# Cross attention: query projection over two tiles in three fp32r terms, keys' sum on GpSimd

**Profiler page.** The page is one execution under the profiler, slowest core; times in us unless marked ns, Lnnn a source line. Parts: engine busy times, 40 slices in busy tenths (PEclk is TensorE's granted clock), DMA queues, the critical chain, the costliest instruction groups (busy, mean ns, idle before and its releaser), DMA issues. The chain is left out here.

```text
span 1188.3 us, 31293 instructions
## 1 busy us (share of the span) xinstructions
PE 1148.1 (97%) x10592; PEld 965.7 (81%) x10592; DVE 890.0 (75%) x1997; ACT 585.2 (49%) x1784; POOL 626.6 (53%) x766
## 2 busy tenths in 40 slices
PE   6999999999999999999998899999999999999998
PEld 6868878888788888888875678878888887799998
DVE  5466878778787787877876787877778879676774
ACT  3444444444444454444544466766667666722221
POOL 0277656656566665566665575545455456612221
PEclk9999999999999999999998899999999999999999
DMA  9512111121111211112121300000000000000000
GB/s 351 192 54 73 55 56 53 53 72 53 54 53 53 72 53 54 53 53 59 53 67 54 143 1 2 2 2 1 1 2 2 1 1 2 2 10 10 18 18 19
DMA packets 26535, 57.23 MB, mean 48 GB/s; under 512 B 3136, under 2 KB 7616, under 8 KB 24768
## 3 DMA queue, kind: packets, MB, share of 16 engines
q1 hardware_dynamic: 26432, 55.96, 14.4%
HBM read 53.86 MB, written 2.10 MB: 47 GB/s over the span
## 5 line engine op out<-in xcount | busy, mean ns | idle before, releaser
L808 PE MATMUL ps<-rounded 128*128 128x256 f32 (+1 forms) x992 | 292.2, 295 | 5.3 <-issue 2.3
L809 PE MATMUL ps<-rounded 128*128 128x256 f32 (+1 forms) x992 | 282.5, 285 | 0.0
L810 PE MATMUL ps<-rounded 128*128 128x256 f32 (+1 forms) x992 | 282.5, 285 | 0.0
L513 POOL TENSOR_TENSOR words<-words 128x384 f32<-128x384 f32 x128 | 132.2, 1033 | 218.2 <-DVE words L1234 217.4
L653 ACT ACTIVATE words<-ps,words 128x257 f32<-128x257 f32 x256 | 119.5, 472 | 210.6 <-DVE words L1217 210.6
L870 PEld LDWEIGHTS ps<-words 128*128 128x128 f32 x1536 | 183.5, 192 | 42.5 <-issue 32.9
L808 PEld LDWEIGHTS ps<-rounded 128*128 128x128 f32 x992 | 186.9, 188 | 33.5 <-issue 30.2
L870 PE MATMUL ps<-words 128*128 (+1 forms) x1536 | 209.9, 285 | 0.0
L810 PEld LDWEIGHTS ps<-rounded 128*128 128x128 f32 x992 | 187.5, 189 | 1.5
L809 PEld LDWEIGHTS ps<-rounded 128*128 128x128 f32 x992 | 187.3, 189 | 1.4
L743 ACT COPY words<-ps 32x256 f32<-32x256 f32 x256 | 93.0, 363 | 58.9 <-PE ps L1020 56.6
(11 more groups left out here) (111 smaller groups left out, 2309.8 us busy)
## 6 DMA issues: line engine op xcount, KB each, us to landing
words<-in_kvT SPq DMA_DIRECT2D x64, 257.0 KB, 2.7
words<-in_kvn SPq DMA_DIRECT2D x64, 256.0 KB, 2.9
words<-in_pairs SPq DMA_DIRECT2D x8, 1024.0 KB, 7.3
words<-in_x SPq DMA_DIRECT2D x2, 1024.0 KB, 9.5
words<-in_qS SPq DMA_DIRECT2D x1, 2048.0 KB, 9.9
words<-in_gu SPq DMA_DIRECT2D x2, 1024.0 KB, 9.4
words<-in_oS SPq DMA_DIRECT2D x1, 2048.0 KB, 7.8
out<-words SPq DMA_DIRECT2D x8, 256.0 KB, 2.1
```

Of the source, the lines that this page charges most:

```text
L513: nc.gpsimd.tensor_tensor(m1[:, i], m1[:, i], m2[:, i], ALU.add).then_inc(rope_added, 1)
L808: nc.tensor.matmul(o, wh, xh, start=first and j == 0, stop=False)
L809: nc.tensor.matmul(o, wh, xl, start=False, stop=False)
L810: ins = nc.tensor.matmul(o, wl, xh, start=False, stop=last and j == n - 1)
```

**Old kernel.**

| | us |
|---|---|
| median of three runs | 1190.99 |
| profiled execution, its own time | 1190.07 |
| span of its trace | 1188.3 |
| TensorE busy, of the span | 1148.1 |
| VectorE, ScalarE, GpSimd busy, of the span | 890.0, 585.2, 626.6 |
| 300 to 500 us (cross attention): TensorE busy | 197.18 |
| 300 to 500 us: VectorE, ScalarE, GpSimd busy | 157.09, 91.71, 122.55 |
| 600 to 640 us (its last tile): TensorE busy | 37.21 |
| 640 to 700 us (into self attention): TensorE busy | 49.71 |

**Reference program.**

```python
# x: 64 batches x 32 queries x 256; ctx_512: 64 batches x 257 keys x 64; all float32
x = x + xattn(layernorm(x), ctx_512)   # 16 heads; the stage that the change touches
x = x + attn(layernorm(x))             # 32 heads, 8 groups, causal
x = x + ffn(layernorm(x))              # gate, up, silu, down

def xattn(hidden_q, kv_c):
    q_hk = (hidden_q @ Wq.T).reshape(Bv, Sv, H, K)
    q_big = einsum('bshk,hkq->bshq', q_hk, w_kc_q)
    q_big = rope(q_big)                       # 192 wide
    kv_r = rope(kv_c)                         # 64 wide
    q_r = einsum('bshq,hqr->bhsr', q_big, W_qr)
    k_r = einsum('bld,hdr->bhlr', kv_r, W_kr)
    attn = softmax(einsum('bhsr,bhlr->bhsl', q_r, k_r))
    ctx_c = einsum('bhsl,bld->bhsd', attn, kv_r)
    ctx_lat = einsum('bhsd,hkd->bhsk', ctx_c, w_kc_kv)
    return ctx_lat @ Wo.T
```

**Modification.** The projection now covers two tiles (256 tokens) at once. `A` and the normalized input are held as a rounded part and a remainder, and the product is made of three fp32r terms with 256 columns; an even step projects one 128-row part of the pair, an odd step the other two. So the first two tiles are projected before the loop, and the last two tiles have no projection. The cosine and sine products, the sums and the product by `SM` work on 256 tokens, the latter once in two steps. VectorE takes the remainders of `A` while the weights are folded; ScalarE and GpSimd split the input. The keys' sum goes from VectorE to GpSimd. The norm's small operations become `tensor_scalar`. The weights of self attention are loaded and split in the last two tiles (before: in the first tile and, for the remainders, the last), and keys and rows have loads and semaphores of their own. Cut to the core:

```diff
-        A = carve(KD, XP, CH * P)
+        A = [rplace(a0, KD, XP, CH * P), rplace(ARENA, KD, XP, CH * P)]
+        top[0] += KD * XP * CH * P
...
+        WQS = place(a0, KD, SG, 2 * P)
...
-            return ps[:, i, 0:CH * P]
+            return ps[:, 1, :] if i else ps[:, 0, 0:FT]
 
         def SC(t, p):
 
-            return ps[:, 0:2, 0:L] if is_tile(t, NT - 1) and p % 2 else ps[:, 2:4, 0:L]
+            late = is_tile(t, NT - 1) or is_tile(t, NT - 2)
+            return ps[:, 0:2, 0:L] if late and p % 2 else ps[:, 2:4, 0:L]
         TR = ps[:, 4:6, 0:(LC + 1) * P]
-        QT = ps[:, 6, :]
+        QT = ps[:, 6, 0:FT]
+        OPX = ps[:, 6, FT:FT + D]
...
+            sp.wait_ge(qb_done, XP * NT)
             sp.dma_start(WQS, a["qS"]).then_inc(ld_s, 16)
...
+            def keys_sum(batch, slot):
+
+                pool.wait_ge(kv_mul, batch + 1)
+                nc.gpsimd.tensor_tensor(KT[:, slot], kraw[:, slot % 2, 0], kraw[:, slot % 2, 1],
+                                        ALU.add).then_inc(kz_roped, 1)
...
+            def split_x_lo(d, par):
+
+                pool.wait_ge(x_hi, d + 1)
+                nc.gpsimd.tensor_tensor(hU[par][:, 1], hnT[:, :, bass.ds(d * FT, FT)], hU[par][:, 0],
+                                        ALU.subtract).then_inc(x_lo, 1)
...
+                        pool.wait_ge(rope_mul, n + 17)
+                        cols = slice(FT, CH * FT) if i else slice(0, FT)
+                        nc.gpsimd.tensor_tensor(m1[:, u, cols], m1[:, u, cols], m2[:, cols], ALU.add).then_inc(rope_added, 1)
...
+                if has_a and p % 2 == 0 and not (is_tile(t, NT - 1) and p >= 4):
+                    at_least(pool, sc_done, n - 1)
+                    keys_sum(4 * t + p // 2 + 2, (p // 2 + 2) % 4)
...
+                if is_tile(t, NT - 2) and p in (1, 5, 7):
+                    if p == 1:
+                        pool.wait_ge(qt_done, 64)
+                    if p == 5:
                         pool.wait_ge(ld_s, 16)
-                    nc.gpsimd.tensor_copy(w_part(0, p - 1), w_raw(p - 1)).then_inc(w_hi, 1)
+                    for k in {1: (0, 1), 5: (2, 3), 7: (4, 5)}[p]:
+                        nc.gpsimd.tensor_copy(w_part(0, k), w_raw(k)).then_inc(w_hi, 1)
...
+            def split_x_hi(d, par):
+
+                nc.scalar.copy(hU[par][:, 0], hnT[:, :, bass.ds(d * FT, FT)]).then_inc(x_hi, 1)
...
+                if i and (has_q or is_tile(t, NT - 2) and p == 1) and not (is_tile(t, -2) and p == 1):
+
+                    act.wait_ge(qt_done, 4 * t + (p - 1) // 2 + 8)
+                    nc.scalar.copy(q_part(p, tp), QT.rearrange("p (b s) -> p b s", b=2 * BT)).then_inc(q_ready, 1)
...
+                    j = 4 * (tp % 2) + p // 2
+                    at_least(pe, rope_mul, n + 15)
+                    if isinstance(t, int) and t < 0:
+
+                        if i == 0:
+                            pe.wait_ge(fold_evac, 4 * j + 4)
+                            pe.wait_ge(fold_lo, 2 * j + 2)
+                            pe.wait_ge(x_lo, 1)
+                    elif tp % 2 == 0 and p == 0:
+                        pe.wait_ge(x_lo, d + 2)
+                    x = hU[1 - tp // 2]
+                    for c in (1, 2) if i else (0,):
                         cols = slice(c * P, (c + 1) * P)
-                        for kc in range(KD):
-                            last = nc.tensor.matmul(QB(i)[:, cols], A[:, kc, p, cols], hnT[:, kc, tok],
-                                                    start=kc == 0, stop=kc == KD - 1)
-                if has_q:
+                        last = product(QB(i)[:, (c - i) * FT:(c - i + 1) * FT],
+                                       [(A[0][:, kc, j, cols], A[1][:, kc, j, cols]) for kc in range(KD)],
+                                       [(x[:, 0, kc], x[:, 1, kc]) for kc in range(KD)])
                     last.then_inc(qb_done, 1)
...
+                if i == 0 and (has_q or is_tile(t, NT - 2) and p == 0) and not (is_tile(t, -2) and p == 0):
+
+                    j = (4 * (tp % 2) + p // 2 + 7) % 8
+                    pe.wait_ge(rope_added, n + 16)
+                    at_least(pe, q_ready, 4 * t + p // 2 + 7)
+                    if p == 2 and has_prev:
+                        pe.wait_ge(op_evac, t)
+                    for c, e in ((0, 0), (1, 1), (2, 0), (2, 1)):
+                        last = nc.tensor.matmul(QT[64 * e:64 * e + 64], SM[:, j, c, 64 * e:64 * e + 64],
+                                                m1[:, 1 - p // 2 % 2, c * FT:(c + 1) * FT], start=c < 2, stop=c == 2)
+                    last.then_inc(qt_done, 1)
...
-                    nc.vector.scalar_tensor_tensor(corr[:, 0], rstd[:, 0], rstd[:, 0], nhalf[:, 0], ALU.mult,
-                                                   ALU.mult).then_inc(ln_step, 1)
+                    nc.vector.tensor_scalar(corr[:, 0], rstd[:, 0], rstd[:, 0], nhalf[:, 0], ALU.mult,
+                                            ALU.mult).then_inc(ln_step, 1)
...
-                    nc.vector.scalar_tensor_tensor(rstd[:, 0], corr[:, 0], 1.5, rstd[:, 0], ALU.add,
-                                                   ALU.mult).then_inc(ln_step, 1)
+                    nc.vector.tensor_scalar(rstd[:, 0], corr[:, 0], 1.5, rstd[:, 0], ALU.add,
+                                            ALU.mult).then_inc(ln_step, 1)
...
+                    wide, deep = (v.rearrange("p (k two) -> p two k", two=2) for v in (hn[:, half], row))
+                    nc.vector.tensor_scalar(wide, deep, mv[:, 0, 0:1], rstd[:, 0], ALU.subtract,
...
+            def fold_rest(p):
+                for kc in range(KD):
+                    dve.wait_ge(fold_evac, 4 * p + kc + 1)
+                    nc.vector.tensor_tensor(A[1][:, kc, p, :], fold_out(4 * p + kc, CH * P), A[0][:, kc, p, :],
+                                            ALU.subtract).then_inc(fold_lo, 1)
+
+            fold_rest(0)
...
-                    r1v = m1[:, i].rearrange("p (c b s) -> p c b s", c=CH, b=BT)
-                    r2v = m2[:, i].rearrange("p (c b s) -> p c b s", c=CH, b=BT)
-                    cos = XCOS.unsqueeze(2).to_broadcast([P, CH, BT, 32])
-                    sin = XSIN.unsqueeze(2).to_broadcast([P, CH, BT, 32])
+                    dve.wait_ge(qb_done, n + 17)
+                    at_least(dve, rope_added, n + 15)
+                    u = p // 2 % 2
+                    if i == 0:
+                        at_least(dve, qt_done, 4 * t + p // 2 + 7)
+                    cols, cs, m = (slice(FT, CH * FT), slice(1, CH), CH - 1) if i else (slice(0, FT), slice(0, 1), 1)
+                    q, r1v, r2v = (v.rearrange("p (c b s) -> p c b s", c=m, b=2 * BT)
+                                   for v in (QB(i), m1[:, u, cols], m2[:, cols]))
+                    cos = XCOS[:, cs].unsqueeze(2).to_broadcast([P, m, 2 * BT, 32])
+                    sin = XSIN[:, cs].unsqueeze(2).to_broadcast([P, m, 2 * BT, 32])
                     nc.vector.tensor_tensor(r1v, q, cos, ALU.mult)
                     nc.vector.tensor_tensor(r2v[0:64], q[64:128], sin[0:64], ALU.mult)
...
-                if next_keys:
-                    keys_sum(batch, slot)
+                if p == 2 and (is_tile(t, NT - 2) or is_tile(t, NT - 1)):
+                    for k in (0, 1) if t == NT - 2 else (4, 5):
+                        w_rest(k)
+                if is_tile(t, NT - 2) and p > 5:
+                    w_rest(p - 4)
```

More of the change, by code:

```diff
@@ L175, in perceiver @@
         kvn = carve(BT, LC + 2, 64)
[L176 to L179, removed]
+        KT = place(ARENA + 6144, BT, L)
+        xq = place(ARENA + 7184, 2, 2, 2 * BT, P)
+        rsp = place(ARENA + 11280, 2, P)
+        m1 = place(ARENA + 11536, 2, CH * FT)
+        m2 = place(ARENA + 13072, CH * FT)
+        WQS = place(a0, KD, SG, 2 * P)
         rq = place(s0, 2, 2, 4 * P)
@@ L260, in perceiver @@
         ld_o = sem("ld_o")
-        ld_kv = [sem(f"ld_kv{i}") for i in range(2)]
+        ld_kr = [sem(f"ld_kr{i}") for i in range(2)]
+        ld_nr = [sem(f"ld_nr{i}") for i in range(2)]
         ld_s = sem("ld_s")
@@ L274, in perceiver @@
         fold_evac = sem("fold_evac")
+        fold_lo = sem("fold_lo")
+        x_hi = sem("x_hi")
+        x_lo = sem("x_lo")
         kz_roped = sem("kz_roped")
@@ L354, in raw, with q_part, x_item, pre_units @@
             return out
-        def q_part(q, p, par):
-            pp = (p + 7) % 8
-            return q[:, 1 - par if p else par, pp // 4, :, 32 * (pp % 4):32 * (pp % 4) + 32]
-        def x_tiles(eng, step):
[L364 to L367, removed]
+        def q_part(p, tp):
+            j = (4 * (tp % 2) + (p - 1) // 2 + 7) % 8
+            par = tp // 2 if tp % 2 == 0 and p == 1 else 1 - tp // 2
+            return xq[:, par, j // 4, :, 32 * (j % 4):32 * (j % 4) + 32]
+        def x_item(p):
+            return 2 * (p // 4) + p % 2, p % 4 // 2
+        def pre_units(step, first, end):
+            for j in range(first, end):
+                for i in range(2):
```

(138 more changed lines are left out.)

48 lines of the change are left out of this document (12 added, 36 removed).

**Outcome.** Change in run time: -2.6%.

The changed kernel takes 1160.58 us (median of four, 1159.17 to 1161.53) against 1191.22 us before (1190.73 to 1192.08) in the same runs: a ratio of 0.9742, with a 95% interval of 0.9726 to 0.9757, or 30.6 us less. The profiled execution took 1159.17 us.

What follows compares the result with a forecast made beforehand. The prediction took TensorE to bound the kernel where the change acts: 49 us less projection, against about 8 us of costs and a few us of waits, gave 1153 us, range 1137 to 1172 us.

Steps and rivals of the forecast that it cites:

- TensorE sets the pace and waits for almost nothing: Cross attention's loop, 200 us from 300 us on: TensorE busy for 197 us, VectorE for 157 us, GpSimd for 123 us.
- 0.38 us less projection a step, 49 us in all: Query projection on TensorE: 1.44 us a step falls to about 1.06 us, saving 49 us over 128 steps.
- The norm's operations get shorter and VectorE is relieved: VectorE: the norm's small operations of 0.46 us should shorten, the keys' sum (1.06 us every second step) leaves; no gain stated.
- Costs of about 8 us, and a few for waits: Folding subtractions, input splits, second end tile without projection, later weights: about 8 us; short loop waits: a few us more.
- GpSimd as the new pace, the way to the other side: Loop: rope products and GpSimd's additions come too late, each step waits 0.4 us or more; about 1197 us; slower 0.05.

**Why the prediction came close, and why its sum was wrong.**

The main cause of the 30.6 us is double: TensorE needs 34 us less for the query projection, and the norm's small operations on VectorE no longer wait for GpSimd, which by itself made the kernel before 13.9 us faster (1177.30 us). Against the kernel with the norm alone, new waits of TensorE take some 19 us back. The prediction of 1153 us, in a range of 1137 to 1172 us, held the 1160.58 us, but in part by luck, by two errors that nearly cancel: the projection's gain was put 15 us too high, and the norm's part was given no price (13.9 us). A third, waits put too low, leaves most of the 7.6 us between forecast and result.

The following sums are ours, from TensorE's timelines: the distance from one start to the next, less the idle time shown, is put down to the line; the wait for the first weights is left out.

| cross attention with folding, us | before | norm alone | all but the three terms | changed |
|---|---|---|---|---|
| query projection | 188.7 | 188.7 | 182.4 | 154.5 |
| all other work | 443.6 | 439.4 | 435.8 | 434.7 |
| idle, ahead of the loop | 3.9 | 5.0 | 7.7 | 9.7 |
| idle, in the loop | 6.6 | 1.7 | 10.6 | 13.0 |
| idle, in the tiles without projection | 5.8 | 5.6 | 8.8 | 8.9 |

"All but the three terms" is the changed kernel with its projection in fp32 again, over two tiles.

Point by point:

- **TensorE sets the pace and waits for almost nothing: half right.** The projection did matter: with it alone back in fp32 the changed kernel took 1184.96 us, 24.4 us more. But the kernel before was not free of waits. With nothing but the norm's operations replaced it took 1177.30 us. Busy time of 197 in 200 us hid this, since records of matmuls overlap and a short gap lies under the modelled end of the one before: where the transpose of the reciprocals (line 900 of the kernel before) waited for VectorE, the distance to the instruction ahead of it was 0.59 us against 0.11 us with the norm replaced, and the trace called 0.32 us of that idle.

- **0.38 us less projection a step, 49 us in all: the mis-sized term.** It measured 0.27 us a step: 2.35 us for two steps after (1.54 and 0.81 us) against 2.88 us before, 34 us in all. The prediction took the pace inside a running sequence, 0.35 us for three products, and multiplied. Each burst's first product takes 0.22 us instead of 0.12 us, and there are two bursts in two steps; that accounts for 0.20 of the 0.23 us by which two steps exceed eighteen products at 0.118 us. The trace before had the sign: the sequence that the pace was read from began at 799.41 us, and its second product at 799.63 us. The wider columns brought little: six fp32 products over two tiles take 2.80 us.

- **The norm's operations get shorter and VectorE is relieved: named, but not priced.** It is worth 13.9 us alone, and 25.8 us on top of the rest of the change (with the norm undone the changed kernel took 1186.42 us, only 4.8 us below the kernel before). Between the two profiled executions, with the norm alone and before, 8.1 us of the difference lie in cross attention and 4.0 us behind it, where the granted clock had fallen in the kernel before (the last point). The mean of 0.46 us of an operation on 128x1 elements was the sign. Such an operation took 0.16 to 0.24 us at the median, and 0.93 and 1.08 us, twice in every tile, where it met one of GpSimd's products; each of these ended within 0.02 us of the product's end. With one input the two small operations take 0.27 and 0.21 us, whatever GpSimd does. The Trainium skill, "SBUF — State Buffer", section "Who interferes with whom", states that a VectorE instruction with two SBUF inputs contends with a GpSimd instruction that reads SBUF. The trace agrees: in the changed kernel with the old norm such an operation, begun at 506.73 us, lasted 0.99 us, to the end of GpSimd's product at 507.71 us. The norm's spread view of the last operation is no part of the gain: contiguous, the kernel took 1160.71 us.

- **Why the norm is worth more in the changed kernel.** TensorE now comes to the norm's transposes before the norm is done, so that the norm's last operation became a wait of 0.7 us a tile, 9.4 us in the loop. The shorter projection is the smaller part of this: with the projection back in fp32 the wait is still 7.3 us, so most of it comes with the rest of the change, the new layout of the steps among it; what in it does this was not tried. With the old norm the wait is 1.4 to 1.8 us, and behind one of these waits the granted clock was 0.66 between 511 and 516 us, a mean over its two levels of 1.2 and 2.4 GHz. Against the changed kernel the old norm cost 12.5 us of idle time and 11.1 us of slower work.

- **Costs of about 8 us, and a few for waits: too low.** Against the kernel with the norm alone, idle time grew by 19.3 us (12.3 to 31.6 us in the table): 4.7 us ahead of the loop, where TensorE waits for the first rows and for GpSimd's additions, 11.3 us in the loop, and 3.3 us in the two tiles without projection. With the projection back in fp32 14.8 of the 19.3 us are already there, so they are a price of the rest of the change more than of the shorter projection. In the loop the norm makes 9.4 us and one wait of 2.6 us where the program's loop over four tiles turns most of the rest. With the norm's transposes one step later the kernel took 1156.43 us, 4.1 us less, and 5.6 us of waits for VectorE's scaling of the context appeared: the wait in front covered half of another.

- **GpSimd as the new pace, the way to the other side: did not happen.** In the loop TensorE never waited for the additions; it did so for 3.1 us ahead of it. The keys' sum back on VectorE cost 5.6 us, about half of it in one wait of 3.5 us instead of 0.6 us at the second step of the first tile.

- The stages behind cross attention took 530.5 instead of 533.8 us, though their instructions are the same. The granted clock there was 0.70 and 0.61 in two stretches of 5 us at 675 and 680 us before, and 1.00 throughout after. With the norm alone it was 1.00 as well, at 529.8 us; but in the changed kernel with the norm's last operation contiguous again it fell there too (0.66 between 650 and 655 us, at 531.0 us). So these few us differ from execution to execution, and that the change causes them is not shown.

The parts do not add up: undone one at a time, the three terms are worth 24.4, the norm 25.8 and the keys 5.6 us, 55.8 us together, while all of the change brings 30.6 us. Put in one after the other they do: the norm alone brings 13.9 us (1177.30 us), the rest of the change with the projection still in fp32 costs 7.7 us (1184.96 us), and the three terms bring 24.4 us (1160.58 us). The order of the batches, the separate loads and the later weights of self attention were not undone by themselves.

**What to carry to other kernels.**

A mean that is far above the median of tiny operations on VectorE is worth a look at what GpSimd does at that moment; operations with one tensor input in their place were worth 13.9 us here, though each takes 0.03 to 0.06 us more than one with two inputs that does not wait. Read the pace of short bursts from a burst of the same length, its first instruction included, and not from the middle of a long one. And when the steps of the engine that sets the pace are laid out anew, look at each thing that arrives just in time for it now: here the norm's result came 0.7 us late in every tile.

**What the runs showed of the hardware that was not expected.**

- In the loop of the changed kernel with the old norm, the first of the two small operations, on one element per partition with two tensor inputs, took from 0.47 to 1.05 us (median 0.998 us): each was begun during a product or an addition of GpSimd and ended 0.01 to 0.02 us after it. The one-input form took 0.265 to 0.274 us in the same places.
- Behind a wait of TensorE of 1.74 us the granted clock was lower: 0.66 as a mean over the next 5 us, part of them at 1.2 instead of 2.4 GHz, with four transposes in 0.70 us instead of 0.44 us. Behind other waits of the same length, as at 439 and 475 us, the clock stayed at 1.00. Waits of 0.7 to 0.8 us, in the changed kernel, had no such effect in any of the thirteen tiles.
- The first fp32r product of a burst takes 0.10 us more than the following ones, from start to start.
